# A decoder layer on one core: a select for one mask product, DMA in the planner's account, and new orders on every engine

## The chip, the core and the metric

The kernel runs on one core of a Trainium2 chip. The metric is the device time of one execution in microseconds (us). The engines are TensorE (PE; its weight loads are shown apart as PEld), VectorE (DVE), ScalarE (ACT), GpSimd (POOL) and SyncE (SP, which here only issues transfers). DMA moves data between HBM and SBUF; PE writes to eight PSUM banks.

## The reference

One decoder layer over x of 4 batches x 256 tokens x 256 channels, fp32. What is computed, in its order:

```
x = x + rms_norm(causal_attention(layernorm(x)) @ w_proj)    # 16 heads of 16, 4 key/value heads, rope
x = x + cross_attention(layernorm(x), ctx) @ o_w + o_b       # 16 heads, rms norm on q and k, biases
h = layernorm(x)
x = x + sum over 8 experts (top 2 of softmax(h @ gate)) of (silu(h @ g) * (h @ u)) @ d   # 176 wide
      + (silu(h @ sg) * (h @ su)) @ sd                       # the shared expert, 352 wide
```

The attention weights of the causal attention are softmax(q k / 4) with every key after the query masked out.

## The kernel before

**Precision.** An fp32 product is made of three products of high and low parts (fp32r): a value is split by ACT (high = a rounded copy) and by POOL or DVE (low = value minus high). For the scores, q and k are split into three bf16 parts that stand stacked in the 96 rows of the contraction.

**Steps.** The work is cut into named steps, each for one batch (`.0` to `.3`): `ln0_T` (transposes of the normed x), `qkv`, `self_T`/`self_Tk` (stacked q and k turned), `self_m0` to `self_m15` (scores of a head, from which DVE takes the row maximum, line 904), `self_nm0/1` (maxima of eight heads turned, then placed by DMA beside the stacked q), `self_s0` to `self_s15` (scores minus maximum; ACT takes the exponential, line 654), `self_v0` to `self_v3` (times the values), `self_o`, `self_y`, `self_proj`; then `xq`, `x_T`, `x_m` (row maxima, line 906), `x_nm`, `x_s`, `x_v`, `x_o`, `x_y`, `x_proj` for the cross attention with `ctx_k` and `ctx_v` from the context; then the feed-forward part: 14 chunks of 128 hidden columns, each `F` (gate and up products on PE, line 1063), tanh (ACT), `Fa` and `Fb` (DVE), for expert chunks `M` (POOL multiplies by the token's weight, line 765), `A` (ACT high at line 690, POOL low at line 759) and `D` (down product on PE, line 1281, summed over all chunks in bank 7). `gl`, `r0` to `r14`, `cpt`, `cb` are the router. `y_out` adds the sum to x on DVE, `store` writes the batch out.

**Masks.** A causal mask enters by a product: in `self_m` and `self_s` the first matmul of a head (lines 1133 and 1176) puts 0 or -3e38 on the two diagonal blocks, 2 x 128 columns, and the scores are added to it.

**Order.** Nothing is scheduled at run time. The table `PLAN` lists for each of the five engines the steps in the order in which they stand on it; `BANKS` says which PSUM bank each PE step takes. Semaphore waits are derived from both. The batches are interleaved: while batch 0 is in its cross attention, batch 1 is in its self attention, and so on, and the `F` and `D` chunks of a batch fill PE among the attention steps of the next. `warm` steps are matmuls on constant data into bank 7 whose result nobody reads (`WARM` has their numbers, 78 in all). `CHUNKS` is the order of the 14 chunks: first the last piece of the shared expert (with the router's logits), then the other two pieces of it, then the 11 expert chunks. `pieces` is the list of weights, loaded through two staging halves: SP issues a load when the piece two before has been split, ACT rounds it (line 577), POOL takes the low part (line 719).

**Buffers near the change.** The context of a batch is loaded into `rot2` once the rope sums of that batch are done (`load_context`). Exponentials go to five slots of `prob`; a slot is free again when the `v` step that reads it is done.

Of the kernel before, what the change touches and what calls it, by code (L numbers as in the profile page):

```python
# [14 lines left out]
P = 128  # L15
# [28 lines left out]
        warm0.0 ln0_T.0 warm1.0 qkv0.0 qkv1.0 warm2.0 self_T0.0 self_Tk.0 self_T1.0 self_T2.0 self_T3.0 self_m0.0 self_m1.0 self_m2.0 self_m3.0  # L44
        self_m4.0 ln0_T.1 self_m5.0 self_m6.0 self_m7.0 self_m8.0 self_m9.0 self_m10.0 self_m11.0 ctx_k.0 self_m12.0 self_nm0.0 self_m13.0 self_m14.0
        qkv0.1 self_m15.0 qkv1.1 ctx_v.0 self_s0.0 self_nm1.0 self_s1.0 self_s2.0 self_s3.0 self_s4.0 self_s5.0 self_s6.0 self_s7.0 self_v0.0
        self_s8.0 self_s9.0 self_s10.0 self_s11.0 self_s12.0 self_s13.0 self_v1.0 self_s14.0 self_T0.1 self_s15.0 self_Tk.1 self_v2.0 self_T1.1
        self_m0.1 self_m1.1 self_m2.1 self_m3.1 self_v3.0 self_m4.1 self_m5.1 self_m6.1 self_m7.1 ln0_T.2 self_m8.1 self_o0.0 self_o1.0 self_m9.1
        self_m10.1 self_m11.1 self_y.0 qkv0.2 qkv1.2 self_m12.1 self_m13.1 self_m14.1 self_m15.1 self_proj.0 ctx_k.1 self_nm0.1 warm3.0 self_s0.1
        self_s1.1 self_s2.1 self_nm1.1 self_s3.1 self_s4.1 self_s5.1 self_s6.1 self_s7.1 ln1_T.0 self_v0.1 self_s8.1 self_s9.1 xq.0 self_s10.1  # L50
        self_v1.1 self_s11.1 self_s12.1 self_s13.1 self_s14.1 self_s15.1 self_Tk.2 self_v2.1 warm4.0 x_T0.0 x_T1.0 self_v3.1 x_m0.0 x_m1.0 x_m2.0
# [1312 lines left out]
```

## Time and profile before

| | |
|---|---|
| median of 3 runs | 339.96 us (338.48 to 342.88) |
| the profiled execution | 339.31 us, of which 336.6 us from the first to the last instruction |
| mean granted PE clock in it | 0.995 of full speed |
| PE busy | 317.5 us (94%) |
| DVE, ACT, POOL busy | 241.8, 193.2, 187.2 us |
| chain that ended last | PE 66%, DVE 16%, POOL 8%, issue 5%, ACT 3%, DMA 2% |

A matmul's row is its time in the engine's pipeline; matmuls overlap, so what a step costs PE is the time from its start to the start of the next step, called its pitch below. Busy PE includes the `warm` matmuls. "Idle before" in a row is how long the engine had nothing to do, with what released it.

### The profile page before, as it was taken

The page shows a single profiled execution, that of the slowest core. Times are in us where ns is not written, and L with a number is a line of the kernel's source. Part 1 is how long each engine was busy: PE and PEld are TensorE (multiplying, and loading weights), DVE is VectorE, ACT ScalarE, POOL GpSimd, SP SyncE. Part 2 cuts the span into 40 slices and gives each one's busy share as a digit, 9 for nine tenths or more (in the row PEclk, how much of TensorE's full clock was granted, in tenths as well). Part 3 has the DMA queues.
Part 4 walks back from the last instruction along what each step waited for, and adds up shares of the span by engine and source line. Part 5 has one row for each costly group of instructions (what it writes and reads, how often), then busy time and mean ns, then how long its engine had stood idle before and what let it go on. Part 6 is the DMA issues. An engine that isn't in the chain of part 4 may idle for free.

```text
span 336.6 us, 8098 instructions
## 1 busy us (share of the span) xinstructions
PE 317.5 (94%) x2945; PEld 264.0 (78%) x2946; DVE 241.8 (72%) x645; ACT 193.2 (57%) x434; POOL 187.2 (56%) x328
## 2 busy tenths in 40 slices
...
GB/s 259 143 64 100 75 175 187 80 121 144 95 83 46 94 35 64 2 5 64 95 35 2 64 2 35 36 31 64 62 4 4 33 2 0 2 2 32 3 0 31
DMA packets 40587, 19.99 MB, mean 59 GB/s; under 512 B 33004, under 2 KB 38860, under 8 KB 40548
## 3 DMA queue, kind: packets, MB, share of 16 engines
...
q8 instruction: 23, 0.38, 0.5%
q14 instruction: 16, 0.13, 0.1%
...
## 4 chain that ended last, share of the span: by engine, by line
PE 66%; DVE 16%; POOL 8%; issue 5%; ACT 3%; DMA 2%; POOLq 0%; DVEq 0%; ACTq 0%
PE bank L1063 27%; PE bank L1281 10%; PE bank L1205 7%; DVE mx L904 5%; PE bank L1145 3%; DVE mx L906 3%; PE bank L1086 2%; PE bank L1120 2%; PE bank L1182 2%; PE bank L1183 2%; DVE xn L829 2%; PE bank L1176 2%; PE bank L1268 2%; PE bank L1292 1%; PE bank L1178 1%
## 5 line engine op out<-in xcount | busy, mean ns | idle before, releaser
L654 ACT ACTIVATE prob<-bank 128x384 f32<-128x384 f32 (+1 forms) x128 | 62.0, 552 | 20.1 <-PE bank L1183 9.8
L759 POOL TENSOR_TENSOR act_l<-stage,act_h 128x256 fp32r<-128x256 f32 (+1 forms) x56 | 41.1, 738 | 36.1 <-ACT act_h L690 36.1
L765 POOL TENSOR_TENSOR stage<-stage 128x256 f32<-128x256 f32 x44 | 32.5, 739 | 25.4 <-DVE stage L1032 19.6
L1027 DVE SCALAR_TENSOR_TENSOR stage<-stage,bank 128x256 f32<-128x256 f32 (+1 forms) x56 | 23.2, 416 | 30.0 <-ACT stage L676 29.5
L906 DVE TENSOR_REDUCE mx<-bank 128x2 f32<-128x512 f32 x64 | 40.7, 679 | 1.2 <-PE bank L1145 1.2
L690 ACT CAST act_h<-stage 128x256 fp32r<-128x256 f32 (+1 forms) x56 | 22.6, 407 | 28.0 <-POOL stage L765 13.3
L676 ACT ACTIVATE stage<-bank 128x256 f32<-128x256 f32 (+1 forms) x56 | 21.5, 387 | 28.8 <-PE bank L1063 14.5
L1281 PE MATMUL bank<-wd_h,act_h 128*128 128x256 f32 (+1 forms) x112 | 33.9, 303 | 1.8 <-POOL act_l L759 1.8
L904 DVE TENSOR_REDUCE mx<-bank 128x3 f32<-128x384 f32 x64 | 31.9, 550 | 4.6 <-PE bank L1135 4.5
L1063 PE MATMUL bank<-fT_h,wg_h 128*128 128x256 f32 (+1 forms) x112 | 33.9, 303 | 0.2 <-DVE mx L906 0.2
L1281 PE MATMUL bank<-wd_l,act_h 128*128 128x256 f32 (+1 forms) x112 | 31.6, 282 | 0.0
L1281 PE MATMUL bank<-wd_h,act_l 128*128 128x256 f32 (+1 forms) x112 | 31.5, 282 | 0.0
L1063 PE MATMUL bank<-fT_l,wg_h 128*128 128x256 f32 (+1 forms) x112 | 31.4, 280 | 0.0
L1063 PE MATMUL bank<-fT_h,wg_l 128*128 128x256 f32 (+1 forms) x112 | 31.4, 280 | 0.0
L1063 PE MATMUL bank<-fT_h,wu_l 128*128 128x256 f32 (+1 forms) x112 | 31.3, 280 | 0.0
L1063 PE MATMUL bank<-fT_h,wu_h 128*128 128x256 f32 (+1 forms) x112 | 31.3, 279 | 0.0
L1063 PE MATMUL bank<-fT_l,wu_h 128*128 128x256 f32 (+1 forms) x112 | 31.2, 279 | 0.0
L1281 PEld LDWEIGHTS bank<-wd_h,act_h 128*128 128x128 f32 (+1 forms) x112 | 21.1, 189 | 3.6 <-ACT act_h L690 2.5
L1032 DVE SCALAR_TENSOR_TENSOR stage<-stage,bank 128x256 f32<-128x256 f32 (+1 forms) x56 | 23.0, 414 | 1.1
L500 DVE COPY oT<-bank 128x256 f32<-128x256 f32 x32 | 13.4, 419 | 13.4 <-PE bank L1205 12.9
L1063 PEld LDWEIGHTS bank<-fT_h,wg_h 128*128 128x128 f32 (+1 forms) x112 | 20.9, 187 | 1.3 <-issue 0.6
L1145 PE MATMUL bank<-KT_x,QT 96*128 96x256 bf16 x128 | 20.3, 280 | 1.3 <-DVE mx L906 1.0
(190 smaller groups left out, 986.4 us busy)
## 6 DMA issues: line engine op xcount, KB each, us to landing
...
```

The lines of the kernel that those rows point to most:

```text
L654: A.activation(prob[:, prob_turn[kind + "_s", b, h], 0:width], banks[kind + "_s", b, h][:, 0:width], ACT.Exp, scale=HD ** -0.5)\
L690: A.copy(act_p[0][0:r, m % 2], act[0:r, m % 2]).then_inc(ah_ready.sem, 1)
L759: L.tensor_tensor(act_p[1][0:r, m % 2], act[0:r, m % 2], act_p[0][0:r, m % 2], ALU.subtract).then_inc(al_ready.sem, 1)
L765: L.tensor_tensor(act[:, n % 2], act[:, n % 2], cb[:, c // 2 % 2, c % 2 * S:(c % 2 + 1) * S], ALU.mult).then_inc(fc_ready.sem, 1)
L904: ins = V.tensor_reduce(mx[:, :, h], ps[:, 0:3 * P].rearrange("p (b k) -> p b k", k=P), AX.X, ALU.max)
L906: ins = V.tensor_reduce(mx[:, 0:TT, h], two(ps[:]), AX.X, ALU.max)
L1027: V.scalar_tensor_tensor(part, part, 1.0, g, ALU.add, ALU.mult).then_inc(fa_ready.sem, 1)
L1032: V.scalar_tensor_tensor(part, part, 0.5, u, ALU.mult, ALU.mult).then_inc(fb_ready.sem, 1)
L1063: ins = e.matmul(out, lhs[i][:, c, lcols], rhs[j][:, c, rcols], start=n == 0, stop=n == len(todo) - 1, skip_group_check=True)
L1145: ins = e.matmul(banks["x_m", b, h][:, t * S:(t + 1) * S], QT[0:SW, h, tile(t)], KT_x[0:SW, h, :], start=True, stop=True, skip_group_check ...
L1205: ins = e.matmul(o, v, p, start=kt == 0, stop=kt == TT - 1, skip_group_check=True, tile_position=(0, VW * j))
L1281: ins = e.matmul(two(Y[:])[:, t], act_p[ai][0:r, m % 2, tile(t)], wd[wi][0:r, c, :], start=m == 0 and t == 0 and i == 0, stop=m == NCH - 1 ...
```

## The change

- **Select for mask.** In batch 3 alone, `self_s` leaves the mask product out (16 products of 256 columns on PE). ACT takes the exponentials of all 384 columns as before, and a new POOL step `self_k` of each head sets the part above the diagonal in the two diagonal blocks of `prob` to zero with one affine_select, before `self_v` may read it.
- **Start.** ACT begins with a copy of one column, so that its function table is loaded ahead of its first transfers. The context of batch 0 goes to `oT` (unused then) and is issued ahead of `rows`; the context weights are pieces 2 and 3 instead of 4 and 5; `ctx_k.0` stands ahead of `self_T0.0` on PE.
- **Moved from POOL to DVE:** in batch 0 the low part of the first weight, the two rope sums, and `q_rest` and `q_low`; at the end, the low parts of the last two chunks, `A12.3` and `A13.3`.
- **Chunks.** One piece of the shared expert (no `M`, no `cb`) is now the last chunk of every batch.
- **Store.** `y_out` and `store` go by halves of 128 tokens.
- **Orders.** `PLAN` and `BANKS` are new throughout; `WARM` has 82 matmuls in 12 places instead of 78 in 6.

The core of the diff:

```diff
-WARM = (12, 8, 23, 12, 15, 8,)
+WARM = (12, 5, 15, 5, 6, 4, 5, 7, 3, 2, 5, 13,)
...
-CHUNKS = [NCH - 1] + list(range(NEC, NCH - 1)) + list(range(NEC))
+CHUNKS = [NCH - 1] + list(range(NEC, NCH - 2)) + list(range(NEC)) + [NCH - 2]
...
+        def context_of(b):
+
+            return ctxT if b else oT[:, 0:KC]
...
+        selected = [b for name, number, b in tokens("gpsimd") if name == "self_k" and number == 0]
+        exp_taken = sem("exp_taken")
+
+        def taken(b, k):
+            return (exp_taken, selected.index(b) * NH + k) if b in selected else exp_ready["self"](b, k)
...
         pieces = [(by_row_chunk("w_attn"), wqkv[0][:], wqkv[1][:]),
+                  (by_row_chunk("k_img_w"), wkv[0][:, :, 0:D], wkv[1][:, :, 0:D]),
+                  (by_row_chunk("v_img_w"), wkv[0][:, :, D:], wkv[1][:, :, D:]),
                   (by_row_chunk("w_proj"), wp[0][:], wp[1][:]),
                   (by_row_chunk("q_w"), wq[0][:], wq[1][:]),
-                  (by_row_chunk("k_img_w"), wkv[0][:, :, 0:D], wkv[1][:, :, 0:D]),
-                  (by_row_chunk("v_img_w"), wkv[0][:, :, D:], wkv[1][:, :, D:]),
...
             def store(b):
-                sp.wait_ge(*x3_ready(b, 1))
-                sp.dma_start(out_v[b], x[:, b]).then_inc(out_done.sem, 16)
+                for t in range(TT):
+                    sp.wait_ge(*x3_ready(b, t + 1))
+                    sp.dma_start(out_v[b][:, t], x[:, b, t]).then_inc(out_done.sem, 16)
...
             def load_context(b):
-                e.wait_ge(*rot_ready(b, TT))
-                e.dma_start(ctxT, a["ctxT"][b]).then_inc(ctx_loaded.sem, 16)
+                if b:
+                    e.wait_ge(*rot_ready(b, TT))
+                e.dma_start(context_of(b), a["ctxT"][b]).then_inc(ctx_loaded.sem, 16)
...
+            e.wait_ge(warm_ready, 1)
+            A.copy(small[:, 7:8], prob[:, 0, 0:1])
             program("scalar", {
...
+            def causal(b, h):
+                e.wait_ge(*taken(b, h + 1))
+                diagonal = prob[:, prob_turn["self_s", b, h], 0:3 * P].rearrange("p (c q) -> p c q", q=P)[:, 0:3:2]
+                L.affine_select(diagonal, diagonal, pattern=[[0, 2], [1, P]], base=0, channel_multiplier=-1, compare_op=ALU.is_ge, fill=0.0)\
+                    .then_inc(exp_ready["self"].sem, 1)
...
             def ffn_add(b):
                 e.wait_ge(*down_done(b, NCH))
-                V.tensor_tensor(x[:, b], two(Y[:]), x[:, b], ALU.add).then_inc(x3_ready.sem, 1)
+                for t in range(TT):
+                    V.tensor_tensor(x[:, b, t], two(Y[:])[:, t], x[:, b, t], ALU.add).then_inc(x3_ready.sem, 1)
...
-                        e.matmul(diagonal(ps), mask_q[:], identb[:].unsqueeze(1).to_broadcast([P, 2, P]),
-                                 start=True, stop=False, skip_group_check=True)
-                        e.matmul(ps[:, 0:S], kT[:, 0:P], qT, start=False, stop=False, skip_group_check=True)
-                        ins = e.matmul(ps[:, S:S + P], kT[:, P:S], qT[:, P:S], start=False, stop=True, skip_group_check=True)
+                        first = b in selected
+                        if not first:
+                            e.matmul(diagonal(ps), mask_q[:], identb[:].unsqueeze(1).to_broadcast([P, 2, P]),
+                                     start=True, stop=False, skip_group_check=True)
+                        e.matmul(ps[:, 0:S], kT[:, 0:P], qT, start=first, stop=first, skip_group_check=True)
+                        ins = e.matmul(ps[:, S:S + P], kT[:, P:S], qT[:, P:S], start=first, stop=True, skip_group_check=True)
```

The first rows of DVE, before (line 829 is `ln0n.0`, 837 `ln0_T.0`, 851 to 856 `qkv` of the two token tiles, 816 to 820 the statistics of batch 1):

```order
L829 TENSOR_SCALAR xn<-x_res,mv,rstd 128x256 x2
L837 TENSOR_TENSOR xT_l<-bank,xT_h 128x512
L851 TENSOR_TENSOR rot<-bank,rope_c 128x320
L853 TENSOR_TENSOR rot<-bank,rope_s 128x160 x2
L856 COPY V_s<-bank 128x4x16
L851 TENSOR_TENSOR rot<-bank,rope_c 128x320
L853 TENSOR_TENSOR rot<-bank,rope_s 128x160 x2
L856 COPY V_s<-bank 128x4x16
```

and now (864 is `ln0n.0`; 542 is the weight's low part, 549 a rope sum, 523 and 531 `q_rest` and `q_low`):

```order
L864 TENSOR_SCALAR xn<-x_res,mv,rstd 128x256 x2
L542 TENSOR_TENSOR wqkv_l<-stage,wqkv_h 128x2x192 x2
L872 TENSOR_TENSOR xT_l<-bank,xT_h 128x512
L886 TENSOR_TENSOR rot<-bank,rope_c 128x320
L888 TENSOR_TENSOR rot<-bank,rope_s 128x160 x2
L891 COPY V_s<-bank 128x4x16
L549 TENSOR_TENSOR rot<-rot 128x320
L886 TENSOR_TENSOR rot<-bank,rope_c 128x320
L888 TENSOR_TENSOR rot<-bank,rope_s 128x160 x2
L891 COPY V_s<-bank 128x4x16
L549 TENSOR_TENSOR rot<-rot 128x320
L523 TENSOR_TENSOR rot<-rot,stack 128x256
```

Five kinds of steps that stood on POOL stand between DVE's own, from `ln0n.0` to the turned heads.

POOL while batch 3 is in its self attention, before (759 is `A`, 765 `M`, 751/753 the rms of `xq.2`, 733/735 layernorm statistics):

```order
L765 TENSOR_TENSOR stage<-stage 128x256
L759 TENSOR_TENSOR act_l<-stage,act_h 128x256
L765 TENSOR_TENSOR stage<-stage 128x256
L759 TENSOR_TENSOR act_l<-stage,act_h 128x256
L765 TENSOR_TENSOR stage<-stage 128x256
L759 TENSOR_TENSOR act_l<-stage,act_h 128x256
L751 TENSOR_TENSOR ms<-ssq,small 128x2
L753 TENSOR_TENSOR rrms<-ms,small 128x2
L765 TENSOR_TENSOR stage<-stage 128x256
L759 TENSOR_TENSOR act_l<-stage,act_h 128x256
L765 TENSOR_TENSOR stage<-stage 128x256
L508 TENSOR_TENSOR kr<-kr,stack 128x256 x2
```

and now (558 is `A`, 794 `M`, 799 the select of `self_k`):

```order
L794 TENSOR_TENSOR stage<-stage 128x256
L799 AFFINE_SELECT prob<-prob 128x2x128
L794 TENSOR_TENSOR stage<-stage 128x256
L799 AFFINE_SELECT prob<-prob 128x2x128 x2
L785 TENSOR_TENSOR ms<-ssq,small 128x2
L787 TENSOR_TENSOR rrms<-ms,small 128x2
L799 AFFINE_SELECT prob<-prob 128x2x128 x2
L558 TENSOR_TENSOR act_l<-stage,act_h 128x256
L767 TENSOR_TENSOR ve<-mv,small 128x2
L769 TENSOR_TENSOR rstd<-ve,small 128x2
L799 AFFINE_SELECT prob<-prob 128x2x128
L558 TENSOR_TENSOR act_l<-stage,act_h 128x256
```

The 16 selects stand among the `M` and `A` steps of batch 0's chunks.

The end of DVE, before (the last `Fa` and `Fb`, and `y_out.3`):

```order
L1027 SCALAR_TENSOR_TENSOR stage<-stage,bank 128x256
L1032 SCALAR_TENSOR_TENSOR stage<-stage,bank 128x256
L1027 SCALAR_TENSOR_TENSOR stage<-stage,bank 128x256
L1032 SCALAR_TENSOR_TENSOR stage<-stage,bank 128x256
L1036 TENSOR_TENSOR x_res<-bank,x_res 128x512
```

and now:

```order
L1062 SCALAR_TENSOR_TENSOR stage<-stage,bank 128x256
L1067 SCALAR_TENSOR_TENSOR stage<-stage,bank 128x256
L1062 SCALAR_TENSOR_TENSOR stage<-stage,bank 128x256
L1067 SCALAR_TENSOR_TENSOR stage<-stage,bank 128x256
L558 TENSOR_TENSOR act_l<-stage,act_h 128x256 x2
L1072 TENSOR_TENSOR x_res<-bank,x_res 128x256 x2
```

The low parts of the last two chunks have come to DVE, and `y_out.3` is two halves.

## Rows read from the trace of the kernel before

**Rows 1.** The page's busy time: us, share of the span, instructions.

```profile
PE 317.5 (94%) x2945; PEld 264.0 (78%) x2946; DVE 241.8 (72%) x645; ACT 193.2 (57%) x434; POOL 187.2 (56%) x328
```

**Rows 2.** Windows by stage: stretch, length, then busy us (instructions) of each engine, granted clock, DMA share, GB/s.

```profile
0.00:31.00 31.00, 27.50 (x190) 18.70 (x192) 21.36 (x54) 12.80 (x23) 19.93 (x46) 1.00 0.45 147
31.00:88.00 57.00, 49.51 (x473) 33.31 (x471) 44.42 (x107) 39.99 (x86) 46.51 (x73) 0.97 0.44 119
88.00:154.00 66.00, 63.06 (x649) 48.43 (x648) 55.66 (x151) 44.66 (x100) 28.94 (x61) 1.00 0.24 54
154.00:327.00 173.00, 172.97 (x1609) 159.68 (x1608) 118.20 (x333) 94.18 (x223) 88.23 (x145) 1.00 0.13 28
```

**Rows 3.** Windows of four shorter stretches, same columns.

```profile
77.40:90.50 13.10, 11.16 (x74) 6.53 (x73) 13.10 (x25) 7.56 (x13) 11.64 (x19) 0.87 0.35 99
131.80:147.00 15.20, 13.67 (x130) 9.37 (x129) 15.04 (x40) 7.34 (x14) 4.98 (x13) 1.00 0.02 4
84.00:88.00 4.00, 4.00 (x15) 1.69 (x14) 4.00 (x9) 0.85 (x2) 4.00 (x5) 0.57 0.02 5
165.00:206.00 41.00, 41.00 (x402) 37.49 (x402) 33.79 (x81) 25.69 (x63) 22.04 (x39) 1.00 0.16 36
```

**Rows 4.** The chain in order of time: start us, us, what (F, then D).

```profile
277.63 4.19 PE bank L1063 x36
...
290.98 0.72 PE bank L1281 x6
```

**Rows 5.** Timeline of PE, 9 to 18 us: start, us, instruction, idle before.

```profile
9.76 0.41 PE L1063 MATMUL bank<-wqkv_h,xT_h 128*128 128x384 f32 x1
...
11.93 5.14 PE L1292 MATMUL bank<-prob 128*128 128x512 bf16 x22
17.49 0.65 PE L1120 MATMUL bank<-identb,stack 128*96 128x128 bf16 x8 [0.42 <-POOL stack L516]
```

**Rows 6.** Timeline of PE: the start of a head's scores, mask product first.

```profile
31.26 0.27 PE L1176 MATMUL bank<-identb,mask_q 128*128 128x256 bf16 x1
31.37 0.27 PE L1178 MATMUL bank<-QT,KT_s 99*128 99x256 bf16 x1
```

**Rows 7.** Timeline of PE at two marks: `x_s0.0`, and `cb0.0`.

```profile
87.95 0.28 PE L1182 MATMUL bank<-QT,KT_x 99*128 99x256 bf16 x1
...
153.73 0.28 PE L1268 MATMUL bank<-stage,sel_exp 72*128 72x256 bf16 x1
```

**Rows 8.** Timeline of DVE, POOL and ACT, 5 to 10 us.

```profile
6.08 1.48 DVE L829 TENSOR_SCALAR xn<-x_res,mv,rstd 128x256 f32<-128x256 f32 x2 [1.19 <-POOL rstd L735]
...
6.42 2.00 POOL L719 TENSOR_TENSOR wqkv_l<-stage,wqkv_h 128x384 fp32r<-128x384 f32 x2 [0.38 <-ACT wqkv_h L577]
...
9.61 0.62 ACT L577 CAST wp_h<-stage 128x512 fp32r<-128x512 f32 x1 [0.72 <-DMA stage<-in_w_proj]
```

**Rows 9.** Timeline of DVE, 72 to 75 us: a two-input operation without POOL beside it.

```profile
72.44 0.42 DVE L508 TENSOR_TENSOR kr<-kr,stack 128x256 f32<-128x256 f32 x1
```

**Rows 10.** Groups of POOL by form: busy us, mean ns, idle before.

```profile
L759 POOL TENSOR_TENSOR act_l<-stage,act_h 128x256 fp32r<-128x256 f32 x52 | 38.0, 736 | 31.6 <-ACT act_h L690 31.6
...
L784 POOL MEMSET sel_exp<- 72x704 f32 x1 | 0.7, 681 | 0.3 <-POOLq L1354 0.3
```

**Rows 11.** Timeline of the end: the chunks' POOL and PE steps, and the sum.

```profile
329.47 0.72 POOL L759 TENSOR_TENSOR act_l<-stage,act_h 128x256 fp32r<-128x256 f32 x1 [0.52 <-ACT act_h L690]
330.15 0.73 POOL L765 TENSOR_TENSOR stage<-stage 128x256 f32<-128x256 f32 x1
...
331.40 0.72 POOL L759 TENSOR_TENSOR act_l<-stage,act_h 128x256 fp32r<-128x256 f32 x1 [0.52 <-ACT act_h L690]
...
332.26 0.36 PE L1281 MATMUL bank<-wd_h,act_h 128*128 128x256 f32 x1 [0.99 <-POOL act_l L759]
...
333.25 0.69 DVE L1036 TENSOR_TENSOR x_res<-bank,x_res 128x512 f32<-128x512 f32 x1 [3.61 <-PE bank L1281]
```

More of the change, by code:

```diff
@@ L43 @@
     "tensor": """
[L44 to L51, printed above, removed]
@@ L52 @@
-        x_m3.0 x_m4.0 x_m5.0 x_m6.0 self_o0.1 self_o1.1 x_m7.0 x_m8.0 x_m9.0 x_m10.0 x_m11.0 x_m12.0 x_nm0.0 x_m13.0 x_m14.0 x_m15.0 warm5.0 x_s0.0
-        x_s1.0 x_s2.0 x_s3.0 self_T0.2 self_y.1 x_s4.0 x_s5.0 x_s6.0 x_s7.0 x_v0.0 x_nm1.0 self_proj.1 self_T1.2 x_v1.0 self_m0.2 x_s8.0 x_s9.0
-        x_s10.0 x_s11.0 x_s12.0 x_s13.0 x_s14.0 x_s15.0 self_m1.2 x_v2.0 self_m2.2 self_m3.2 self_m4.2 self_m5.2 self_m6.2 self_m7.2 x_v3.0 self_m8.2
-        self_m9.2 ctx_v.1 self_nm0.2 x_o0.0 x_o1.0 ln0_T.3 self_m10.2 self_m11.2 self_m12.2 self_m13.2 x_y.0 ctx_k.2 qkv0.3 qkv1.3 self_m14.2
```

253 lines of the change are left out of this document (139 added, 114 removed).

## The prediction

> **What bounds the kernel now.** I read the page first, then windows by stage, then the chain in order of time, and last the timelines of the places that change. On the page PE is busy 317.5 us of a span of 336.6 [rows 1], so it is the engine to look at, but busy time holds `warm` matmuls that compute nothing and counts the pipeline's depth. The windows part the span in two [rows 2]. From 154 to 327 us PE is busy 172.97 of 173 us, with DVE at 118 and POOL at 88: PE alone bounds this stretch. Before 154 us it does not. From 77.4 to 90.5 and from 131.8 to 147 us DVE is busy 13.10 of 13.10 and 15.04 of 15.20 us, with the row maxima of the cross attention [rows 3].
>
> To size this I gave each PE step its pitch where it stands behind another: `F` 1.40 (4.19 over 3) and `D` 0.72 us [rows 4], and so for the other kinds. All steps without `warm` sum to 280.4 us. The other 56.2 us of the span are lost: warm-ups (78 at some 0.22 us, as 22 in 4.7 us of pitches [rows 5], so 17 us) and waits. The loss runs up to a mark as the mark's time minus the work listed ahead of it in the table of the order. It is 37.0 us at `x_s0.0` (87.95, 50.9 us of work ahead) and 44.9 us at `cb0.0` (153.73, 108.8 ahead) [rows 7]. From there to the last chunks it grows by only 5.6 us in 173, mostly the 0.09 us by which an `F` or `D` costs more behind a bf16 step; the last `D` chunks lose 2.1 us, and 3.6 us follow the last one. So there are three things to win: PE work, the loss before 154 us, and the end.
>
> **Mask product.** A mask product starts at 31.26 and the next at 31.37 [rows 6], 0.11 us each. Sixteen less are 1.8 us, and batch 3's `self_s` steps lie in the full stretch in the new order too (125.7 to 153 us of work ahead), so all of it is span: **-1.8**.
>
> The select has no row. Nearest are POOL's two-input operation on the same 256 columns, 0.736 us, and its memset, 0.681 us for 704 columns, so 0.25 for 256 [rows 10]. It reads one input where the first reads two: I take 0.55, with 0.25 and 0.74 as bounds. Between `self_s0.3` and `self_v2.3` PE has 28.1 us of work, POOL 13.9 without selects; with 16 of 0.55 it has 22.7, with 0.74 25.7. Before, POOL was busy 22.04 of the 41 us there [rows 3]. What hides the selects is this slack and the heads between `self_s` and its `self_v`. Behind a waiting select stand `A` and `M`, for which `D` on PE waits. I count **0**, and up to +1 at 0.74.
>
> **Start.** `ln0n.0` takes 1.48 us for two operations because the second stands still while POOL works on the first weight's low part from 6.42 on [rows 8]; without POOL beside them such operations take 0.41. That low part is now DVE's, behind `ln0n.0`, and costs about 1.0 us (two halves of 384 columns, by 0.42 for 256 [rows 9]), which lies beside the transposes and ACT's cast. That gives 0.7. The rope sums and `q_rest`, `q_low` cost DVE 0.42 instead of POOL's 0.7 to 0.9, but stand in one queue: 0.2 more. `qkv0.0` goes from 9.76 to about 9.0, `self_T0.0` from 17.49 to about 16.6 [rows 5]: 0.9 sooner, and `ctx_k.0` (1.4 us) has taken the place of eight `warm` matmuls there.
>
> The rule that bears on this is in the Trainium skill, page "SBUF — State Buffer", section "SBUF: two separate sides": DVE and GpSimd share a port pair as an exclusive lock, taken by a DVE operation in a two-port mode or with two SBUF inputs. The 1.48 us row agrees. By that rule the same lock meets the steps moved to DVE, which all read two SBUF operands.
>
> ACT casts the second weight ahead of `ln0_T.0` now. That weight's place was taken by `w_proj`, whose cast waited for its transfer until 9.61 [rows 8], behind the large `rows` transfer. In the new order `rows` is issued some 1.2 us later, behind the context, so I expect the weight by 7 us, ahead of the transposes.
>
> **From there to `cb0.0`.** I summed DVE's durations in both orders up to `x_m15.1`: 110.8 us before, 113.3 now. 4.0 of them are the steps moved into the first 17 us, where DVE stood idle half the time, so behind `self_m0.0` it has 1.5 less. Its waits between the two marks were 20.8 us. I expect 1.6 less: `W7.0` no longer stands among batch 0's exponentials on ACT, and `self_v3.0` no longer waits on DVE behind two layernorm steps of batches 2 and 3. DVE so reaches `x_m15.1` 0.9 + 1.5 + 1.6 = 4.0 us sooner. PE has 2.1 us less work behind it at that mark, so 1.9 of the 4.0 is gain; with a little from `x_v3.1` and the router I take **-2.0**. Bounds: 0, if DVE's waits stay and the start is eaten, and -5.0, if PE finds `F` chunks to fill the stretch of row maxima too. The clock fell to its lower level, 1.2 GHz, around 84 us, as `x_m.0` fed PE slowly (0.57 granted over 84 to 88 [rows 3]); the new order still has that stretch, so I count nothing for it.
>
> **Orders later.** PE enters an fp32r step from another kind 159 times instead of 151, both ways counted: four entries more at 0.09 us, **+0.3**.
>
> **The end.** Now each chunk goes POOL, ACT, POOL: `M` 0.73, its wait for `A` high on ACT 0.52, low 0.72, a beat of 1.95 us, and PE waits for it (0.99 us before the last `D`) [rows 11]. In the new order the last chunk needs no `M`, and both last low parts are DVE's. From the end of `F12.3`, `D12.3` is held up by DVE's `Fa`, `Fb` of the last chunk and then its low part, about 3.3 us after, where PE would come at 2.8; so 0.5 is lost instead of 2.1: **-1.6**. The two halves of `y_out` cost the same 0.69 us; the first half's store goes out 0.35 sooner and the second has half the bytes: **-0.2** (0 to -0.4).
>
> **Sum.** The profiled execution took 339.3: 339.3 - 1.8 - 2.0 + 0.3 - 1.6 - 0.2 = **334.0 us**. The median of the runs shown is 0.6 above that execution, so 2% below it is 333.2. About 2% is what a measurement of this kernel can tell from no change.
>
> **Rivals.** (a) The early gain is kept in full: -5.0 instead of -2.0 gives 331.0. For it speaks that chunks of batch 0 stand ahead of `x_m.1` in the new order; against it, that DVE was full there, and PE has few ready chunks. (b) The lock eats the start: six moved DVE operations (rope sums, `q_rest`, `q_low`) each wait for half of a POOL operation, 0.35 us, so 2.1 us, and the early gain is gone: 336.0. The 1.48 us row speaks for it; against it, that POOL has lost the very work that DVE took. The skill's rule named above makes (b) likelier than the idle DVE alone would. (c) POOL becomes the bound and the kernel is slower than before. It decides between `self_s0.3` and `self_v2.3`: 13.9 + 16 s against 28.1 us. At 0.89 us per select POOL is full; at 1.22 the whole gain of 5.3 us is gone, and at 1.35 the time is 341.4. Against it: such a select would cost nearly twice the two-input operation. (d) The second weight comes late, as `w_proj` did: ACT holds `ln0_T.0` for 2.5 us, and the time is 336.5.
>
> **How the numbers follow.** The forecast has 0.46, (a) 0.25, (b) 0.14, (c) 0.07, (d) 0.08. Under 333.2 lie nearly all of (a) and a third of the forecast: faster 0.39. Over 346.8 lies only the far end of (c): slower 0.04. The rest is 0.57. The forecast's own range is 332 to 336; with (a), (b) and (d) it becomes 330 to 338.5, leaving out (c) and the ends of (a).
>
> **What would show it.** `ln0n.0` at 0.8 us and `self_T0.0` near 16.6 (start); the second weight's cast before 8 us, or (d); DVE's two-input rows of the first 18 us at 0.42, or up to 1 us for (b); `cb0.0` at 150.5 with 107.6 us of work ahead, so 42.9 lost; a select at 0.25 to 0.74 us, and no idle PE between `self_s0.3` and `self_v2.3`, or waits on `act_l` and `prob` for (c); under 0.6 us idle before the last two `D`. Wrong altogether would be a new wait late on, between 154 and 320 us, where I have counted none.

## The result, and the profile after

The changed kernel takes 344.28 us (median of 17 runs, 342.9 to 346.1) where the kernel before takes 338.76 in the same comparison. The ratio is 1.0158, with a 95% interval from 1.0144 to 1.0171. That is 5.5 us more by the medians (5.4 by the ratio), where the prediction had 5.3 us less. It lies within 2% of no change, but far above the range of 330 to 338.5.

The profiled execution took 344.71 us, of which 342.2 lie between the first and the last instruction. The page's busy time after, which answers to [rows 1]:

```profile
PE 319.0 (93%) x2933; PEld 264.4 (77%) x2934; DVE 250.9 (73%) x659; ACT 194.6 (57%) x435; POOL 188.6 (55%) x334
```

PE has 12 instructions fewer and is busy longer. The windows by stage, columns as in [rows 2], show in which stage:

```profile
0.00:31.00 31.00, 26.87 (x193) 18.94 (x195) 24.72 (x65) 13.90 (x27) 16.29 (x42) 1.00 0.45 146
31.00:88.00 57.00, 49.10 (x482) 34.36 (x481) 46.87 (x106) 41.24 (x89) 45.82 (x71) 1.00 0.47 127
88.00:154.00 66.00, 60.46 (x591) 44.66 (x590) 55.28 (x147) 40.68 (x85) 27.04 (x56) 0.95 0.20 48
154.00:327.00 173.00, 171.30 (x1582) 155.73 (x1581) 117.39 (x330) 94.30 (x223) 92.55 (x158) 1.00 0.15 28
```

Between 88 and 154 us PE did 591 instructions instead of 649, at a mean granted clock of 0.95, where it had been 1.00. Behind 154 us it is no longer quite full: 171.30 of 173. Where in that third stage, shorter windows of the changed kernel tell:

```profile
137.00:142.00 5.00, 2.75 (x16) 0.86 (x16) 5.00 (x10) 1.84 (x3) 3.37 (x8) 0.99 0.02 6
142.00:146.00 4.00, 3.61 (x23) 2.91 (x24) 3.83 (x19) 2.48 (x5) 0.87 (x4) 0.50 0.00 0
146.00:150.00 4.00, 4.00 (x35) 2.11 (x34) 2.23 (x10) 1.27 (x4) 0.00 (x0) 0.66 0.03 7
```

and the same windows of the kernel before:

```profile
137.00:142.00 5.00, 4.22 (x41) 2.72 (x30) 5.00 (x11) 0.40 (x1) 1.51 (x5) 1.00 0.01 2
142.00:146.00 4.00, 3.59 (x42) 2.02 (x41) 3.92 (x15) 3.25 (x6) 0.83 (x4) 1.00 0.04 8
146.00:150.00 4.00, 4.00 (x53) 2.79 (x50) 3.84 (x16) 3.07 (x5) 0.00 (x0) 1.00 0.02 5
```

In both, DVE is full from 137 to 142 us with the row maxima of `x_m.1`. Before, PE did 41 instructions beside them, now 16. Then the granted clock stands at 0.50, which is the lower level of 1.2 GHz, and it stays there into the third window (from 141.9 to 148.7 us), just when the heads `x_s.1` need PE (35 instructions instead of 53). The dip that the kernel before had around 84 us [rows 3] is gone from this execution.

**The loss up to a mark**, worked out as in the prediction (the mark's time minus the PE work listed ahead of it). The last three columns belong to experiments below.

| mark | before | changed | busy_x_m1 | to_cb00 | to_x_m01 |
|---|---|---|---|---|---|
| `self_s0.1` | 25.6 | 22.9 | 21.8 | 23.0 | 22.2 |
| `ln1_T.0` | 25.8 | 26.2 | 25.1 | 26.2 | 25.5 |
| `F0.0` | 40.7 | 42.1 | 41.1 | 42.2 | 41.5 |
| `x_m0.1` | 40.9 | 42.5 | 41.5 | 42.6 | 41.8 |
| `x_m15.1` | 43.2 | 45.2 | 45.1 | 45.3 | 44.5 |
| `x_s0.1` | 43.7 | 46.5 | 45.8 | 46.6 | 44.7 |
| `self_m0.3` | 44.7 | 49.5 | 46.4 | 48.3 | 45.7 |
| `self_nm0.3` | 45.2 | 50.9 | 47.6 | 51.2 | 46.2 |
| `F0.3` | 49.8 | 57.0 | 53.8 | 56.0 | 50.9 |
| `D11.3` | 50.5 | 59.3 | 56.2 | 56.9 | 51.8 |
| `D13.3` | 52.6 | 60.3 | 57.2 | 59.0 | 53.9 |

At `cb0.0` the loss is 49.8 instead of 44.9 [rows 7]; the forecast was 42.9. The marks stand in the timeline of PE:

```profile
89.40 0.27 PE L1220 MATMUL bank<-QT,KT_x 99*128 99x256 bf16 x1
...
157.37 0.39 PE L1306 MATMUL bank<-stage,sel_exp 72*128 72x256 bf16 x2
```

**The start.** The timelines of DVE, ACT and PE in the changed kernel, which answer to [rows 8] and [rows 5]:

```profile
5.86 0.73 DVE L864 TENSOR_SCALAR xn<-x_res,mv,rstd 128x256 f32<-128x256 f32 x2 [1.18 <-POOL rstd L769]
12.33 0.48 DVE L549 TENSOR_TENSOR rot<-rot 128x320 f32<-128x320 f32 x1
6.55 0.83 ACT L619 CAST wqkv_h<-stage 128x768 fp32r<-128x768 f32 x1 [4.26 <-DMA stage<-in_w_attn]
7.97 0.62 ACT L619 CAST wkv_h<-stage 128x512 fp32r<-128x512 f32 x1 [0.58 <-DMA stage<-in_k_img_w]
9.94 0.41 PE L1099 MATMUL bank<-wqkv_h,xT_h 128*128 128x384 f32 x1 [1.56 <-DVE xT_l L872]
17.10 0.65 PE L1156 MATMUL bank<-identb,stack 128*96 128x128 bf16 x8
```

`ln0n.0` takes 0.73 us, as expected. But the first weight comes later. Its load now stands on SP behind the one of `ident`, as the rows of the kernel before and of the changed one show, and it took 4.7 us to land instead of 3.7:

```profile
1.25 0.47 SPq L536 DMA_DIRECT2D stage<-in_w_attn  x1
1.82 0.43 SPq L577 DMA_DIRECT2D stage<-in_w_attn  x1
```

Its cast begins at 6.55 us (5.51 before), and at 6.1 to 6.8 us in all 13 profiled executions that have this start. In this execution ACT then waited 0.58 us for the second weight too, with the cast of `ln0_T.0` behind it.

**Around `ln1n.0`.** The timelines of DVE, POOL and PE, where the loss grows by 3.3 us within 7:

```profile
63.12 2.32 DVE L864 TENSOR_SCALAR xn<-x_res,mv,rstd 128x256 f32<-128x256 f32 x2 [0.77 <-POOL rstd L769]
63.05 2.24 POOL L542 TENSOR_TENSOR wu_l<-stage,wu_h 128x440 fp32r<-128x440 f32 x2
65.50 0.65 PE L1122 MATMUL bank<-ident,xn 128*128 128x128 f32 x4 [0.77 <-DVE xn L864]
```

The same two operations that take 0.73 us at the start take 2.32 here, beside the low part of a weight on POOL. They end 0.15 us after it.

**DVE up to the row maxima of `x_m.1`.** The windows from the first row maximum of batch 0 (`self_m0.0`) to the one of `x_m15.1`, before and then now, columns as in [rows 2]:

```profile
20.84:142.37 121.53, 111.27 (x1070) 82.41 (x1068) 100.85 (x242) 79.42 (x175) 79.59 (x140) 0.99 0.36 92
20.80:142.50 121.70, 108.10 (x1052) 79.56 (x1051) 102.98 (x239) 78.15 (x167) 79.39 (x138) 1.00 0.35 92
```

DVE comes to `x_m15.1` no sooner. Its idle time fell from 20.7 to 18.7 us, but its busy time rose from 100.85 to 102.98 us, with three instructions fewer. Two places alone give more than this rise: 1.6 us are `ln1n.0`, and 1.1 us are the two operations of `xq_rest.0`, which took 0.42 and 0.43 us before ([rows 9] has the first) and now stand beside the next weight's low part on POOL:

```profile
73.74 1.98 DVE L523 TENSOR_TENSOR kr<-kr,stack 128x256 f32<-128x256 f32 x2 [0.19 <-ACT stack L669]
73.05 2.39 POOL L542 TENSOR_TENSOR wu_l<-stage,wu_h 128x440 fp32r<-128x440 f32 x2 [0.97 <-ACT wu_h L619]
```

**The select and the end.** POOL's group of the select by form, and then the timeline of the end (ACT, DVE, PE, DVE, SP), which answers to [rows 11]:

```profile
L799 POOL TENSOR_SCALAR_AFFINE_SELECT prob<-prob 128x256 f32<-128x256 f32 x16 | 6.2, 409 | 3.1 <-ACT prob L697 3.1
```

```profile
336.42 0.71 ACT L733 CAST act_h<-stage 128x256 fp32r<-128x256 f32 x2 [0.81 <-POOL stage L794]
336.86 0.95 DVE L558 TENSOR_TENSOR act_l<-stage,act_h 128x256 fp32r<-128x256 f32 x2 [0.34 <-ACT act_h L733]
337.43 0.36 PE L1319 MATMUL bank<-wd_h,act_h 128*128 128x256 f32 x1 [0.81 <-DVE act_l L558]
...
339.12 0.76 DVE L1072 TENSOR_TENSOR x_res<-bank,x_res 128x256 f32<-128x256 f32 x2 [1.31 <-PE bank L1319]
339.57 0.81 SPq L588 DMA_DIRECT2D out<-x_res  x2
```

The second-to-last `D` still waits 0.81 us, the last one not at all.

### The profile page after: what moved, and what is told of

It reads as the page before. It is cut to its first block, busy times and chain, and to the rows that moved or that the text cites. A ratio compares the mean times of both kernels' runs of the same rounds, so it can differ in the third digit from the quotient of the medians.

```text
span 342.2 us, 8171 instructions
## 1 busy us (share of the span) xinstructions
PE 319.0 (93%) x2933; PEld 264.4 (77%) x2934; DVE 250.9 (73%) x659; ACT 194.6 (57%) x435; POOL 188.6 (55%) x334
## 4 chain that ended last, share of the span: by engine, by line
PE 59%; DVE 19%; POOL 8%; issue 5%; ACT 4%; DMA 4%; SPq 0%; POOLq 0%; ACTq 0%; DVEq 0%
PE bank L1099 24%; PE bank L1319 9%; PE bank L1243 6%; DVE mx L939 4%; PE bank L1181 3%; PE bank L1156 2%; DVE mx L941 2%; DVE xn L864 2%; PE bank L1122 2%; PE bank L1220 2%; PE bank L1221 2%; DMA stage<-in_k_img_w 2%; PE bank L1255 2%; PE bank L1306 1%; DMA QT<-stack 1%
## 5 line engine op out<-in xcount | busy, mean ns | idle before, releaser
L558 POOL TENSOR_TENSOR act_l<-stage,act_h 128x256 fp32r<-128x256 f32 (+1 forms) x54 | 39.8, 738 | 32.8 <-ACT act_h L733 30.6
L941 DVE TENSOR_REDUCE mx<-bank 128x2 f32<-128x512 f32 x64 | 39.6, 679 | 1.1 <-PE bank L1181 1.0
L733 ACT CAST act_h<-stage 128x256 fp32r<-128x256 f32 (+1 forms) x56 | 22.5, 408 | 31.2 <-POOL stage L794 20.4
L1181 PE MATMUL bank<-KT_x,QT 96*128 96x256 bf16 x128 | 19.6, 275 | 1.8 <-DVE mx L941 1.3
```

The source lines that it names most:

```text
L558: engine.tensor_tensor(act_p[1][0:r, m % 2], act[0:r, m % 2], act_p[0][0:r, m % 2], ALU.subtract).then_inc(al_ready.sem, 1)
L733: A.copy(act_p[0][0:r, m % 2], act[0:r, m % 2]).then_inc(ah_ready.sem, 1)
L941: ins = V.tensor_reduce(mx[:, 0:TT, h], two(ps[:]), AX.X, ALU.max)
L1181: ins = e.matmul(banks["x_m", b, h][:, t * S:(t + 1) * S], QT[0:SW, h, tile(t)], KT_x[0:SW, h, :], start=True, stop=True, skip_group_check ...
```

## The experiments

### Which stretch of the new order costs

An order can be cut in time: the steps that started before the cut in the changed trace stand in the new order, the rest in the order before, and the banks are given out anew. These kernels use the changed kernel's code, the chunk order before and the mask products. The diffs show PE's row alone; the rows of the other engines change with it.

**start_only**: cut at 17.1 us (`self_T0.0`).

```diff
-CHUNKS = [NCH - 1] + list(range(NEC, NCH - 2)) + list(range(NEC)) + [NCH - 2]
+CHUNKS = [NCH - 1] + list(range(NEC, NCH - 1)) + list(range(NEC))
...
-... self_m4.0 ln0_T.1 self_m5.0 self_m6.0 ctx_v.0 self_m7.0 ...
+... self_m4.0 ln0_T.1 self_m5.0 self_m6.0 self_m7.0 ...
```

> Changed kernel's code and order up to self_T0.0 (17.1 us), from there on the kernel before: its order, its chunk order, its mask products; the stores stay in halves. If the start's gain is real and kept (loss at self_T0.0 1.8 us less in the changed kernel's trace, with ctx_k.0 done ahead): about 337.5 us, 1.8 less than before. If the order behind it cannot use an earlier start, since it was made for the old times and waits for later things: 339 to 340, no gain.

Measured: 338.46 us against 339.08, ratio 0.9978 (0.9948 to 1.0007), which does not tell it from no change. The profiled execution was the slowest of the ten, 340.67 us. In it `self_T0.0` came at 16.62 us, but at `F0.0` the loss was 43.4 us, 2.7 more than before. Its windows show the clock on the way:

```profile
22.00:26.00 4.00, 2.61 (x22) 1.49 (x21) 3.97 (x10) 1.34 (x4) 1.94 (x6) 0.98 0.20 66
26.00:30.00 4.00, 4.00 (x20) 3.55 (x18) 3.20 (x9) 0.55 (x4) 0.82 (x2) 0.60 0.20 43
60.00:64.00 4.00, 2.15 (x18) 1.42 (x17) 2.51 (x8) 1.85 (x7) 3.39 (x11) 0.92 0.45 148
64.00:68.00 4.00, 4.00 (x36) 2.73 (x33) 0.85 (x3) 2.91 (x6) 3.78 (x4) 0.65 0.01 3
```

`ctx_k.0` had moved from among `self_m.0` into the start, PE had less to do there (22 instructions from 22 to 26 us), and the clock fell right after; and again at 63 us. That the move of `ctx_k.0` brought the first fall is my reading and was not tested. In that execution an earlier start was given back while the clock fell.

**to_self_s01**: cut at 58.5 us.

```diff
-... self_s7.1 self_v0.1 warm7.0 self_v1.1 ln1_T.0 self_s8.1 self_s9.1 self_s10.1 self_s11.1 self_s12.1 self_s13.1 xq.0 ...
+... self_s7.1 ln1_T.0 self_v0.1 self_s8.1 self_s9.1 xq.0 self_s10.1 self_v1.1 self_s11.1 self_s12.1 self_s13.1 ...
```

> Changed order up to self_s0.1 (58.5 us), the order before from there on, no select. The changed kernel had lost 2.7 us less there. If that gain can be kept: 336.5. If it is given back right behind, whoever orders the rest (ln1_T.0 stood behind PE's and ACT's other work, +3.0 in 7 us of the changed trace): 339 or more.

Measured: 340.23 us, ratio 1.0036 (1.0000 to 1.0072). At `self_s0.1` the loss was 22.5, 3.1 us less than before, and at `xq.0` 28.3 against 26.9. In its windows the granted clock is 0.66, 0.50 and 0.56 from 60 to 72 us. The 2.7 us less at `self_s0.1` in the changed kernel did not reach the next stage: `self_proj.0`, which leads over `ln1n.0` to it, started there 0.6 us later than before (54.91 against 54.29).

**to_cb00**: cut at 157.3 us (`cb0.0`).

```diff
-... x_v2.1 cb0.0 F3.0 F4.0 x_v3.1 self_m8.3 self_m9.3 cb1.0 F5.0 ...
+... x_v2.1 F3.0 D2.0 cb0.0 F4.0 x_v3.1 ctx_v.2 D3.0 self_nm0.3 self_m8.3 ...
```

> Changed order up to cb0.0 (157.3 us), then the order before, its chunk order, its mask products and its last chunks. If the damage done by 157 us is all that comes from the early part: 339.3 + 4.9 = 344.2 with no further loss late on. If the later losses (another 3.9 us between cb0.0 and the last chunks) are also set off by the early part, for instance by a backlog on DVE: 346 or more. If the early part were innocent: 340.

Measured: 344.8 us (four runs), ratio 1.0167 (1.0119 to 1.0215). So the changed kernel's loss comes from the part up to 157 us; all that the change does behind it, select, end and orders together, moves the ratio from 1.0167 to 1.0158, which is far inside that interval. The two come to `self_nm0.3` with the same loss (51.2 and 50.9), though not by quite the same way: here the half clock was shorter (3.4 us instead of 6.8), and `D2.0`, ahead of `cb0.0`, had to wait 1.7 us for its low part.

**to_x_m01**: cut at 130.9 us, ahead of `x_m1.1`. Against to_cb00 only the stretch from there to `cb0.0` differs, on all engines (on DVE `Fa2.0` and `Fb2.0` stand among the row maxima again, and `self_v3.2` later), with `F3.0` and `D2.0` among the row maxima as before. Such work of another step on PE, in a stretch that DVE paces, is called filler below:

```diff
-... x_m5.1 x_m6.1 x_m7.1 self_o0.2 self_o1.2 x_m8.1 x_m9.1 x_m10.1 x_m11.1 x_nm0.1 x_m12.1 ...
+... x_m5.1 x_m6.1 F3.0 x_m7.1 x_m8.1 x_m9.1 x_m10.1 self_v3.2 x_m11.1 x_m12.1 x_nm0.1 self_o0.2 D2.0 ...
```

> Changed code and order up to x_m0.1 (130.9 us), from there on the order before, its chunk order, its mask products, its last chunks. So F3.0 and D2.0 stand among the row maxima of x_m.1 again, where to_cb00 (344.8) does not have them; the chunk order of the change had made D2.0 depend on the routing weights and with it moved both behind cb0.0. If their absence there starves TensorE and fells its clock: no half clock between 137 and 150 us here, and 339.1 + 1.6 (lost more at x_m0.1) = 340.7. If the clock falls there for what happens earlier, or the fillers do not matter: 343 to 345.

Measured: 339.89 us, ratio 1.0024 (1.0002 to 1.0045), 4.9 us less than to_cb00. The windows of to_cb00 first, then those of to_x_m01:

```profile
137.00:142.00 5.00, 2.81 (x17) 0.92 (x16) 5.00 (x10) 1.91 (x3) 3.37 (x8) 1.00 0.02 6
142.00:146.00 4.00, 3.52 (x23) 2.97 (x24) 3.79 (x20) 2.38 (x5) 0.87 (x4) 0.57 0.00 0
```

```profile
137.00:142.00 5.00, 3.89 (x40) 2.62 (x40) 4.91 (x11) 1.53 (x4) 3.10 (x8) 1.00 0.00 1
142.00:146.00 4.00, 3.58 (x32) 2.01 (x29) 4.00 (x11) 2.59 (x5) 0.83 (x4) 1.00 0.01 4
```

With the fillers PE does 40 instead of 17 instructions beside the maxima and the clock stays up. The new chunk order had taken `D2.0` away. Three chunks used to need no routing weights (`F0` to `F2`); now the third one, chunk 0, needs `M0` and so `cb0.0`, and its `D2.0` cannot stand ahead of `cb0.0`. `F3.0` needs no routing weight and could have stayed (f3_in_x_m1 below); the new order has it behind `cb0.0` as well. Through these cuts the 5.4 us split up: +0.8 up to `x_m0.1`, +4.9 from there to `cb0.0`, -0.3 behind (each from the difference of two ratios, by 339). With four runs of to_cb00 the last two are known to somewhat under 2 us, as I estimate from the intervals, so 4.9 is clear of nothing and -0.3 is not. What the fillers' place is worth alone this pair does not say, as the other engines' order changed with it.

### The clock in x_m.1

**busy_x_m1**: the changed kernel, with idle PE time filled by repeating a product.

```diff
-                for t in range(TT):
+                for t in (t for _ in range(3 if b == 1 and h >= 7 else 1) for t in range(TT)):
                     ins = e.matmul(banks["x_m", b, h][:, t * S:(t + 1) * S], QT[0:SW, h, tile(t)], KT_x[0:SW, h, :], start=True, stop=True,
                                    skip_group_check=True)
```

> Changed kernel, but PE issues the products of x_m7.1 to x_m15.1 three times instead of once, into the same places of the same banks (some 2 us of TensorE work in a stretch where DVE's row maxima make it wait anyway). If the clock's fall to 0.5 at 141.9 us (6.8 us long in the changed trace) follows from TensorE's idleness in that stretch and costs half of what runs through it: no half clock there, cb0.0 2 to 3.4 us sooner, time 341 to 342.3. If the clock's fall costs nothing, since PE waits for DVE there in any case: 344.3, as the changed kernel.

Measured: 341.18 us, ratio 1.0064 (1.0040 to 1.0088), 3.1 us faster than the changed kernel with 36 matmuls more. Its windows:

```profile
137.00:142.00 5.00, 4.95 (x47) 4.22 (x46) 4.92 (x10) 1.24 (x2) 3.38 (x8) 1.00 0.02 6
142.00:146.00 4.00, 3.96 (x46) 2.24 (x45) 4.00 (x24) 3.04 (x6) 0.87 (x4) 1.00 0.01 4
```

From `x_s0.1` to `self_m0.3` the loss grows by 0.6 us instead of 3.0. The mean granted clock of its eight executions was 0.994 to 1.0, that of the changed kernel's seventeen 0.983 to 0.993. The clock's fall is shown to cost about 3 us by itself: 3.1 by the medians, 2.4 between these two marks. The Trainium skill, page "TensorE: Matmul & The Clock Gate", Part 1, says that "the default state is throttled, and activity releases the throttle"; this pair of traces agrees, with 0.50 granted behind 16 instructions and 1.00 behind 47.

**f3_in_x_m1**: the changed kernel with `F3.0` alone moved back.

```diff
-... x_m8.1 x_m9.1 x_m10.1 x_m11.1 x_nm0.1 ...
+... x_m8.1 x_m9.1 F3.0 x_m10.1 x_m11.1 x_nm0.1 ...
...
-... x_v2.1 cb0.0 F3.0 F4.0 x_v3.1 ...
+... x_v2.1 cb0.0 F4.0 x_v3.1 ...
```

> Changed kernel with F3.0 moved on PE from behind cb0.0 into the row maxima of x_m.1 (ahead of x_m10.1), where the kernel before had it; banks given out anew. If the loss there is missing filler work: 1.4 us less from F3.0 alone (342.9), and 3 us more off if the clock then stays at its upper level (340 to 341). If PE's slack in that stretch is not on the path: 344.3.

Measured: 344.31 us, ratio 1.0136 (1.0098 to 1.0174), no gain that can be told. At `self_m0.3` 2.4 us were won (47.1 lost instead of 49.5), with the clock down for a shorter stretch. At `self_nm0.3` only 0.4 were left (50.5 instead of 50.9). PE's longest wait from 150 to 175 us (total, times, longest):

```profile
PE bank L1165 <- DMA QT<-stack: 1.7, 1, 1.7
```

PE now came too early for the stacked q of batch 3, which DMA turns; in the changed kernel the same wait is 0.5 us. What is ahead of the filler must be ready sooner too, or the gain becomes a wait.

**tail_hold**: tail_only (below), with the same repetition in `x_m.0`.

```diff
+                for t in (t for _ in range(3 if b == 0 and h >= 7 else 1) for t in range(TT)):
```

> As tail_only (the order before), with the products of x_m7.0 to x_m15.0 issued three times, to keep TensorE busy in the stretch where the clock fell before (84 to 87.4 us, in the profile of tail_only 83.2 to 90.0). If the fall costs there: 337.0 to 337.7 against 338.6, and no half clock. If PE waits for DVE there anyway: 338.6, or more where a repeated product comes in the way of what stands behind it.

Measured: 339.65 us (337.31 to 341.23), ratio 1.0004 (0.9972 to 1.0036), so no gain over tail_only (0.9981). The mean granted clock was 0.995 or more in all twelve executions, yet they spread over 4 us; those at 0.999 or 1.0 alone lie between 337.31 and 339.68. So a clock that is held is no gain by itself, and what spreads these runs stays open.

### The port beside ln1n.0

**bias_first**: busy_x_m1, with two POOL steps exchanged.

```diff
-... ln1s.0 W10.0 bias.0 W11.0 ...
+... ln1s.0 bias.0 W10.0 W11.0 ...
```

> As busy_x_m1, and on POOL bias.0 stands ahead of W10.0 again, so that POOL waits for ln1n.0 instead of starting a weight's low part beside it. In the changed trace ln1n.0 took 2.32 us (63.12 to 65.44) beside W10.0's low part (63.05 to 65.29); before, the two did not meet and it took 0.73. If POOL's operation held it up: ln1n.0 0.7 us, ln1_T.0 1.6 us sooner, and 341.2 - 1.6 = 339.6 in all, since the chain over ln1_T.0, xq.0 and x_T0.0 feeds the row maxima. If another thing gives the time of x_T0.0, or the later weights now hold it up: 341.2.

Measured: 340.54 us, ratio 1.0042 (1.0017 to 1.0067), against 1.0064 (1.0040 to 1.0088); the timeline of DVE:

```profile
62.74 0.74 DVE L860 TENSOR_SCALAR xn<-x_res,mv,rstd 128x256 f32<-128x256 f32 x2 [0.77 <-POOL rstd L765]
```

2.32 us have become 0.74, so the meeting is shown. Of the 1.6 us the kernel keeps about 0.6 by the medians (the intervals overlap, so it may be nothing): PE has `self_v1.1` ahead of `ln1_T.0`, and by this trace it gave the time then (`self_v1.1` from 63.49, `ln1_T.0` at 64.27 us). The Trainium skill, page "SBUF — State Buffer", section "SBUF: two separate sides", calls the port pair of DVE and GpSimd an exclusive lock held for a whole instruction; the two rows agree with it.

### The select

**no_select**: the changed kernel with its mask products back, and **busy_no_select**: busy_x_m1 likewise.

```diff
-... M6.0 self_k0.3 M7.0 self_k1.3 self_k2.3 xq.2 self_k3.3 self_k4.3 A8.0 ...
+... M6.0 M7.0 xq.2 A8.0 ...
```

> Changed kernel without the select: batch 3 has its sixteen mask products on PE again, all orders otherwise the same. If the select is hidden and the product's time was saved: 1.8 us more than the changed kernel, 346.1. If the selects on POOL held up A and M (and so D on PE) by more than the products cost: equal to the changed kernel or faster, 342 to 344, with the wait of 1.7 us around self_v2.3 gone.

> As busy_x_m1 without the select: the sixteen mask products of batch 3 are back on PE. With the clock held the spread is smaller. If the select is hidden: 341.2 + 1.8 = 343.0. By the two traces without and with select (0.9 us less lost without): 342.1. If the waits behind the selects cost as much as the products: 341.2.

Measured: no_select 343.7 us, ratio 1.0130 (1.0087 to 1.0174), which does not tell it from the changed kernel. With the clock held it is 342.17, ratio 1.0095 (1.0062 to 1.0128) against 1.0064 (1.0040 to 1.0088). So the select earns about 1.0 of its 1.8 us, though the intervals overlap. By the two traces it is 0.7: from `self_s0.3` to `D13.3` 9.5 us are lost with the select and 8.4 without, and 1.8 us of products are saved.

**tail_only** and **tail_and_select** ask the same in the order before, together with the end. In batch 3 alone the chunk order is the new one.

```diff
+LATE = [NCH - 1] + list(range(NEC, NCH - 2)) + list(range(NEC)) + [NCH - 2]
...
-... cpt.3 D2.3 cb0.3 cb1.3 cb2.3 cb3.3 cb4.3 cb5.3 F4.3 F5.3 D3.3 ...
+... cpt.3 cb0.3 cb1.3 cb2.3 cb3.3 cb4.3 cb5.3 F4.3 F5.3 D2.3 D3.3 ...
-... self_neg1.3 ln1s.2 bias.2 ...
+... self_k0.3 self_neg1.3 self_k1.3 self_k2.3 self_k3.3 self_k4.3 ln1s.2 self_k5.3 bias.2 ...
```

> The kernel before with the end of the change alone: in batch 3 the chunk without a product by its routing weight goes last, the last two low parts on DVE, the stores in halves; D2.3 goes behind F5.3 and the cb copies ahead of A2.3, since chunk 0 now comes third. By the changed trace's last chunks (1.1 us less lost, 3.3 instead of 3.6 us behind): 339.1 - 1.4 = 337.7. If the third chunk's later readiness is paid on PE: 339.

> As tail_only, and in batch 3 the select on POOL in place of the mask products, each right behind its exponential in POOL's order of before. If selects are hidden there: another 1.8 us less, 335.9. If waits behind them take back half of it, as the changed trace's 0.9 us suggests: 336.8. If they take all of it: 337.7, equal to tail_only.

Measured: 338.59 us, ratio 0.9981 (0.9961 to 1.0001), and 337.93, ratio 0.9972 (0.9953 to 0.9992). So the end gives 0.6 us (the interval just reaches no change), and the select in this order 0.3 by the ratios and 0.7 by the medians, with intervals that overlap. The longest wait of PE from 163 to 190 us, where tail_only has none, names a part of what became of its 1.8 us:

```profile
PE bank L1238 <- POOL prob L794: 0.8, 1, 0.8
```

`self_v1.3` waits there for selects behind `ln1s.2`, `bias.2` and `ln2s.1` on POOL. PE also runs ahead of ACT: without the product a head costs PE 0.17 us instead of 0.28, while ACT's exponentials follow each other at about 0.4; that PE then stands before full banks is likely, but not shown. Of the end, tail_only's trace shows both sides: from `D11.3` to `D13.3` 0.8 us lost instead of 2.1, but 1.0 more from `F3.3` to `D11.3`, as chunk 0 comes third and waits for the routing weights.

### A wait late on

**d9_sooner**: busy_x_m1, with `D9.2` and `D10.2` each ahead of an `F` of batch 3. In the changed kernel PE's waits from 158 to 343 us include these two:

```profile
PE bank L1319 <- DVE act_l L558: 0.8, 1, 0.8
PE bank L1319 <- POOL act_l L558: 0.8, 1, 0.8
```

The first is the one of the end; the second is `D11.2`.

```diff
-... F0.3 F1.3 gl.3 F2.3 D9.2 D10.2 D11.2 cpt.3 ...
+... F0.3 D9.2 F1.3 gl.3 D10.2 F2.3 D11.2 cpt.3 ...
```

> As busy_x_m1, and on PE D9.2 stands ahead of F1.3 and D10.2 ahead of F2.3. In the changed trace D11.2 waited 0.8 us for its low part, whose chain (A11.2 on ACT, then POOL) begins when D9.2 is over, and D9.2 stood behind F2.3. If that wait is a cost of the new order: 341.2 - 0.8 = 340.4. If the router of batch 3 on DVE, ahead of Fa13.2, holds up D13.2 anyway: 341.2.

Measured: 341.52 us, ratio 1.0076 (1.0050 to 1.0102), no gain. The wait has moved on to the routing weights of batch 3, as the only wait of this kernel from 295 to 320 us shows:

```profile
PE bank L1292 <- DVE cp L1044: 1.4, 1, 1.4
```

### A faster version

**start30_tail** and **start30_tail_select**: the new start up to `self_s0.0` (30 us), the order before from there, the end of tail_only, and in the second the select of tail_and_select.

```diff
-... warm3.0 self_s0.0 self_s1.0 self_s2.0 self_s3.0 self_s4.0 self_s5.0 self_nm1.0 self_s6.0 self_v0.0 self_s7.0 ...
+... warm3.0 self_s0.0 self_nm1.0 self_s1.0 self_s2.0 self_s3.0 self_s4.0 self_s5.0 self_s6.0 self_s7.0 self_v0.0 ...
```

> Changed code and order up to self_s0.0 (30 us), then the order before with the end of tail_only. In the traces of the changed code self_s0.0 came 0.9 to 1.5 us sooner, tail_only gave 0.2% or 0.5 us. If both are kept: 339.1 - 0.9 - 0.5 = 337.7. If the order before gives the start back, by waits or by a further fall of the clock as in start_only (at 25.8 and 63.4 us): 338.6, as tail_only.

> As start30_tail with the select of batch 3 in place of its mask products, each right behind its exponential on POOL. If it earns what it did in the changed kernel with the clock held (some 1.0 of the 1.8 us): 336.7. If waits take it all, as the 0.3 us between tail_only and tail_and_select suggest: 337.5.

Measured: 337.63 us, ratio 0.9961 (0.9937 to 0.9984), and 336.79 us, ratio 0.9931 (0.9903 to 0.9958). The second beats the kernel before by 2.3 us and the changed kernel by 7.7 (by the ratios). Here the select gives 0.8 by the medians and 1.0 by the ratios, though the intervals of the two overlap.

## Why the prediction was wrong, point by point

- **The failed step** is "From there to `cb0.0`", forecast at -2.0. In the traces it was +4.9 (loss 49.8 instead of 44.9), 6.9 us off, by two of its terms.
- **Its first term** is that DVE reaches `x_m15.1` 4.0 us sooner (0.9 by the start, 1.5 by less work, 1.6 by fewer waits). DVE began that maximum at 142.52 us, before at 142.37, and between 141.5 and 143.1 in the seven other profiled executions that have the new order on DVE up to there. The waits did fall, by 2.0 us, but the work took 2.1 us more instead of 1.5 less, and of the start's 0.9 nothing was left in this execution (first maximum at 20.80, before 20.84). So the loss at `x_m15.1` was 2.0 above before instead of 1.9 below: 3.9 us off. I had summed durations from the old trace, as if none would change by what POOL does beside it.
- **Its second term** is the clock, counted at nothing since "the new order still has that stretch". I had watched `x_m.0` at 84 us. From `x_m15.1` to `cb0.0` the loss grows by 4.6 us instead of 1.7, behind the half clock from 141.9 us. That is 2.9 us, and busy_x_m1 takes 3.1 us off the changed kernel by the clock alone. I had counted that PE has 2.1 us less work beside the maxima of `x_m.1` (`F3.0` and `D2.0`), but as time alone, and had not asked what their absence does to the clock. The cut between to_cb00 and to_x_m01 puts 4.9 us of the measured time on the stretch from `x_m0.1` to `cb0.0`; that it equals the 4.9 us above is chance.
- **The chunk order** I priced only where it helps, at the end. That it makes the third chunk of each batch wait for the routing weights stood in the diff; it is why `D2.0` left that stretch. At the end of batch 3 alone it costs 1.0 us.
- **The start** was right in its size and wrong in its use. `ln0n.0` took 0.73 us (0.8 forecast), and `self_T0.0` came at 16.0 to 17.1 us in the 12 profiled executions that had the new start and no half clock ahead of that mark, in ten of them at 16.3 to 16.8 (16.6 forecast); the thirteenth, start30_tail's, had a half clock from 11.5 us and 18.5. In the profiled pair it was 17.10, with ACT's 0.58 us of waiting for the second weight (no_select had the first weight's cast at the same 6.55 us, no such wait, and 16.58). That the first weight's load is issued later stood in SP's order, and I had not seen it. The gain was gone at `ln1_T.0`, by the port at `ln1n.0` and by `self_proj.0`, which came no sooner.
- **Mask product, -1.8, select 0**: the product's pitch was right, the select shorter (0.41 us, 0.55 taken). The net gain is 0.3 to 1.0 us by the three pairs, none of them clear of its intervals. What I called slack on POOL is slack on average; the select has an ACT step ahead and `ln1s`, `bias` and `ln2s` in its queue, and PE waits at `self_v`.
- **Orders later, +0.3**: from `self_nm0.3` to `D13.3` 9.4 us are lost instead of 7.4. With the 1.1 won at the end that is 3.1 more: about 1.0 behind the select, 1.6 from `F0.3` to `D13.2` (1.8 instead of 0.2, among it the 0.8 at `D11.2`), 0.5 spread out. This is the "new wait late on" that I had named and given no price.
- **The end, -1.6 and -0.2**: -1.1 in the changed trace (1.0 lost from `D11.3` on instead of 2.1), since `D12.3` waits 0.81 us where I had 0.5, and -0.3 for the stores.
- **The rivals.** (a) fell. (b) fell at its place: the moved operations took 0.41 to 0.55 us. But its mechanism held elsewhere: at `ln1n.0` (1.6 us), because `W10.0` had come ahead of `bias.0` on POOL, and at `xq_rest.0` (1.1 us), beside the next weight's low part. (c) fell: 0.41 us, with POOL busy 28.79 of the 41 us of [rows 3], as this window of the changed kernel shows.

```profile
165.00:206.00 41.00, 40.69 (x382) 37.88 (x380) 32.91 (x83) 23.90 (x59) 28.79 (x53) 1.00 0.19 28
```

- (d) came true in part: the second weight's cast began at 7.97 us, not by 7, and took away the start's gain at `qkv0.0` in that execution (9.94 us; 8.8 to 9.7 in the others but one).

What stays open: the spread of tail_hold, the 0.5 us spread over the late order, and how the 4.9 us of the cut part between `F3.0`, `D2.0` and the other engines' order there.
